# One exponential a tile in the graph attention heads: the maximum of leaky-ReLU's branches taken before it

## The edit

The exponential grows with its argument, so the larger of the two exponentials is the exponential of the larger argument. Both arguments are top + slope g and something more: (1 - slope)g in the first, (slope - 1)f in the second. TensorE now spreads the row (slope - 1)f alone (`below`), from the same three bf16 parts, right after g's row; ScalarE moves it to SBUF once a head (`below_out`). For each tile VectorE computes max(below, (1 - slope)g) + top in one operation (`summed`), reading `top` from its bank, and ScalarE takes one exponential of it in place, with slope g as its bias. The bank of `below` is free after its drain, where that of `low` was held until the head's last tile. The wait for a free slot of `exp_b` moves from ScalarE to VectorE. A fourth column, (1 - slope)g, is kept beside f, g and slope g, so that the products of those columns grow by one column each. `fs_t` moves from `low_b` into a part of `ht_all`.

```diff
-        V0, V3 = H0 + 4, F + 4
-        w0_sb = sb("w0_sb", [P, KF, H0 + 3])
+        V0, V3 = H0 + 5, F + 5
+        w0_sb = sb("w0_sb", [P, KF, H0 + 4])
...
-        wo3_sb = sb("wo3_sb", [P, H3 * KF, F + 3])
+        wo3_sb = sb("wo3_sb", [P, H3 * KF, F + 4])
...
-        low_b = sb("low_b", [P, KF, N])
-        fs_t = low_b
+        below_b = sb("below_b", [P, N])
+        fs_t = ht_all[:, KF:2 * KF, :]
...
-        fg_b = sb("fg_b", [P, T, 3 * H3])
+        fg_b = sb("fg_b", [P, T, 4 * H3])
...
-            fills["back", ("g3", h)] = [("g", 1 + h)]
-            fills["back", ("fb", h)] = [("top", 1 + h), ("low", 1 + h)]
+            fills["back", ("g3", h)] = [("g", 1 + h), ("below", 1 + h)]
+            fills["back", ("fb", h)] = [("top", 1 + h)]
...
-        held_until = {("top", 0): ("ab0", T - 1), ("low", 0): ("ab0", T - 1)}
+        held_until = {("top", 0): ("ab0", T - 1)}
...
-            held_until["top", 1 + h] = held_until["low", 1 + h] = ("ab", h, T - 1)
+            held_until["top", 1 + h] = ("ab", h, T - 1)
...
                 s = stream_and_slope(idx)[0]
-                pool.wait_ge(*after(b, sig.value("larger_" + s, (idx, j))))
+                pool.wait_ge(*after(b, sig.value("exp_" + s, (idx, j))))
                 pool.tensor_tensor(high_exp(idx, j).bitcast(I32), high_exp(idx, j).bitcast(I32), edge_t[:, j, :], ALU.mult)\
...
-            def spread_f(b, idx):
-                s = stream_and_slope(idx)[0]
-                first = min(idx, 1) if idx <= H3 else idx
-                for key, columns in ((("top", idx), [top_f[:, idx, :]]),
-                                     (("low", idx), [top_f[:, idx, :], *[part[:, idx, :] for part in f_parts]])):
-                    for count in highest(b, *free(b, key), sig.value("top_f_" + s, idx), *([sig.value("f_part_" + s, (first,
-                                         2))] if key[0] == "low" else ())):
-                        pe.wait_ge(*count)
-                    spread(bank(key), columns).then_inc(filled(key), 1)
+            def spread_below(b, idx):
+                s, key = stream_and_slope(idx)[0], ("below", idx)
+                for count in highest(b, *free(b, key), sig.value("f_part_" + s, (min(idx, 1) if idx <= H3 else idx, 2))):
+                    pe.wait_ge(*count)
+                spread(bank(key), [part[:, idx, :] for part in f_parts]).then_inc(filled(key), 1)
+
+            def spread_top(b, idx):
+                s, key = stream_and_slope(idx)[0], ("top", idx)
+                for count in highest(b, *free(b, key), sig.value("top_f_" + s, idx)):
+                    pe.wait_ge(*count)
+                spread(bank(key), [top_f[:, idx, :]]).then_inc(filled(key), 1)
...
                     spread_g(b, 1 + h)
+                    spread_below(b, 1 + h)
                     yield "fb", h
-                    spread_f(b, 1 + h)
+                    spread_top(b, 1 + h)
...
+            def below_out(b, idx):
+
+
+                if idx == 0:
+                    needed = [product_of(("sum", G1 - 1), -1), sig.value("with_b2", 1, -1)]
+                else:
+                    needed = [moved(("top", idx - 1)) if idx > 1 else moved(("top", H3 + 1), -1)]
+                drain(b, ("below", idx), below_row(idx), needed=needed)
+
...
-                if j == 0:
-
-                    for count in highest(b, product_of(("top", idx)), product_of(("low", idx)), *([product_of(("sum",
-                                         G1 - 1), -1), sig.value("with_b2", 1, -1)] if idx == 0 else ())):
-                        act.wait_ge(*count)
-                held = (idx - 1) * T + j - SLOTS
-                if idx and held >= 0:
-                    act.wait_ge(*after(b, product_of(("a3", held // T, T - 1))))
-                act.activation(high_exp(idx, j), bank(("top", idx))[:], ACT.Exp, bias=f_and_g(idx)[1][:, j:j + 1])\
-                    .then_inc(emptied(("top", idx)) if j == T - 1 else sig.raised("high_exp_" + s, (idx, j)), 1)
-                if j >= 2:
-                    act.wait_ge(*after(b, sig.value("larger_" + s, (idx, j - 2))))
-                act.activation(low_exp(idx, j), bank(("low", idx))[:], ACT.Exp, bias=f_and_g(idx)[2][:, j:j + 1])\
-                    .then_inc(emptied(("low", idx)) if j == T - 1 else sig.raised("low_exp_" + s, (idx, j)), 1)
+                act.wait_ge(*after(b, moved(("top", idx)) if j == T - 1 else sig.value("summed_" + s, (idx, j))))
+                act.activation(high_exp(idx, j), high_exp(idx, j), ACT.Exp, bias=f_and_g(idx)[2][:, j:j + 1])\
+                    .then_inc(sig.raised("exp_" + s, (idx, j)), 1)
...
-                          src=bank(key)[:, 0:2 * (H0 + 3)].rearrange("p (t n) -> p t n", n=H0 + 3))
+                          src=bank(key)[:, 0:2 * (H0 + 4)].rearrange("p (t n) -> p t n", n=H0 + 4))
+                yield "fb0"
+                below_out(b, 0)
...
+                    yield "g3", h
+                    below_out(b, 1 + h)
...
-                dve.tensor_scalar(w0_sb[:, :, H0 + 2], w0_sb[:, :, H0 + 1], SLOPE_0, None, ALU.mult).then_inc(constants, 1)
+                dve.tensor_scalar(w0_sb[:, :, H0 + 2], w0_sb[:, :, H0 + 1], SLOPE_0, None, ALU.mult)
+                dve.tensor_scalar(w0_sb[:, :, H0 + 3], w0_sb[:, :, H0 + 1], 1 - SLOPE_0, None, ALU.mult).then_inc(constants, 1)
...
-            def larger(b, idx, j):
+            def summed(b, idx, j):
...
-                dve.wait_ge(*after(b, moved(("low", idx)) if j == T - 1 else sig.value("low_exp_" + s, (idx, j))))
-                dve.tensor_tensor(high_exp(idx, j), high_exp(idx, j), low_exp(idx, j), ALU.max)\
-                   .then_inc(sig.raised("larger_" + s, (idx, j)), 1)
+                if j == 0:
+                    for count in highest(b, product_of(("top", idx)), moved(("below", idx))):
+                        dve.wait_ge(*count)
+                held = (idx - 1) * T + j - SLOTS
+                if idx and held >= 0:
+                    dve.wait_ge(*after(b, product_of(("a3", held // T, T - 1))))
+                dve.scalar_tensor_tensor(high_exp(idx, j), below_row(idx), f_and_g(idx)[3][:, j:j + 1], bank(("top", idx))[:],
+                                         ALU.max, ALU.add)\
+                   .then_inc(emptied(("top", idx)) if j == T - 1 else sig.raised("summed_" + s, (idx, j)), 1)
...
                     yield "ab0", j
-                    larger(b, 0, j)
+                    summed(b, 0, j)
```

More of the change, by code:

```diff
@@ L124, in gat_mix_program @@
         rows = {n: sb(n + "_bc", [P, F]) for n in ("bo", "b2", "fb2", "gamma", "beta")}
-        wa = sb("wa", [P, KF, 3 * H3])
-        wa_hi, wa_lo = sb("wa_hi", [P, KF, 3 * H3], F32R), sb("wa_lo", [P, KF, 3 * H3], F32R)
+        wa = sb("wa", [P, KF, 4 * H3])
+        wa_hi, wa_lo = sb("wa_hi", [P, KF, 4 * H3], F32R), sb("wa_lo", [P, KF, 4 * H3], F32R)
         split = {}
@@ L181, in gat_mix_program @@
         adj_i = exp_b[:, SLOTS - T:SLOTS, :].bitcast(I32)
-        given = {"wq": h_sb[:, 0:2, :], "wk": h_sb[:, 2:4, :], "wv": low_b[:, 0, :].rearrange("p (k n) -> p k n", n=F),
+        given = {"wq": h_sb[:, 0:2, :], "wk": h_sb[:, 2:4, :], "wv": below_b[:].rearrange("p (k n) -> p k n", n=F),
                  "w2": xbb[:].rearrange("p a n -> p (a n)").rearrange("p (k n) -> p k n", n=2 * F),
@@ L225, in gat_mix_program @@
         assert not any(left.values()), left
-        fills = {("pre", "g0"): [("g", 0)], ("pre", "fb0"): [("top", 0), ("low", 0)], ("mid", "v"): ["v0", "v1"],
+        fills = {("pre", "g0"): [("g", 0)], ("pre", "fb0"): [("below", 0), ("top", 0)], ("mid", "v"): ["v0", "v1"],
                  ("back", "fg"): ["fg"]}
@@ L332, in f_and_g, with below_row @@
             if idx == 0:
-                return [vals_0[:, :, H0 + 1 + i] for i in range(3)]
+                return [vals_0[:, :, H0 + 1 + i] for i in range(4)]
             if idx <= H3:
-                return [fg_b[:, :, i * H3 + idx - 1] for i in range(3)]
-            return [vals_b[:, H3 % 2, :, F + 1 + i] for i in range(3)]
+                return [fg_b[:, :, i * H3 + idx - 1] for i in range(4)]
+            return [vals_b[:, H3 % 2, :, F + 1 + i] for i in range(4)]
         def high_exp(idx, j):
             return exp_a[:, j, :] if idx == 0 else exp_b[:, ((idx - 1) * T + j) % SLOTS, :]
-        def low_exp(idx, j):
-            return exp_a[:, T + j % 2, :] if idx == 0 else low_b[:, j % 2, :]
+        def below_row(idx):
+            return exp_a[:, T, :] if idx == 0 else below_b[:]
         def exp1(g, t, hh):
@@ L658, in pre_stream @@
                         for k in range(KF):
-                            last = pe.matmul(bank(key)[:, i * (H0 + 3):(i + 1) * (H0 + 3)], x0_t[:, k, t * P:(t + 1) * P],
+                            last = pe.matmul(bank(key)[:, i * (H0 + 4):(i + 1) * (H0 + 4)], x0_t[:, k, t * P:(t + 1) * P],
                                              w0_sb[:, k, :], start=k == 0, stop=k == KF - 1)
@@ L664, in pre_stream @@
                 yield "fb0"
```

(19 more changed lines are left out.)

## The program it belongs to

```python
Wh = x @ W
f1, f2 = Wh @ a[:O], Wh @ a[O:]
e = f1[:, None] + f2[None, :]
e = jnp.where(e > 0, e, slope * e)
e = jnp.where(adj > 0, e, NEG_INF)
attn = jax.nn.softmax(e, axis=-1)
out = attn @ Wh
```

## The kernel as it stood

| what | value |
|---|---|
| median time | 3,022.41 us |
| span of the profiled execution | 3,022.6 us |
| TensorE products, busy | 2,654.9 us (88%) |
| TensorE weight loads, busy | 1,957.3 us (65%) |
| VectorE busy | 2,060.8 us (68%) |
| ScalarE busy | 1,224.7 us (41%) |
| GpSimd busy | 824.6 us (27%) |
| weighted products waiting for GpSimd's mask, first layer | 27.6 us |
| their weight loads waiting for it, fourth and first layer | 129.5 and 35.1 us |
| drain of a 128 x 512 bank to SBUF by ScalarE (L858) | 616 ns |

### Profiler output for the unedited kernel

The page is one execution under the profiler, slowest core; times in us unless marked ns, Lnnn a source line. Parts: engine busy times, 40 slices in busy tenths (PEclk is TensorE's granted clock), DMA queues, the critical chain, the costliest instruction groups (busy, mean ns, idle before and its releaser), DMA issues.

```text
span 3022.6 us, 47320 instructions
## 1 busy us (share of the span) xinstructions
PE 2654.9 (88%) x17446; PEld 1957.3 (65%) x17540; DVE 2060.8 (68%) x5487; ACT 1224.7 (41%) x2273; POOL 824.6 (27%) x641
## 2 busy tenths in 40 slices
PE   5789899898989989899898989989899898989976
PEld 4366757666576766667667576666667666576664
DVE  5685876848577584866858577584866758577463
ACT  1234353443524434353443525334353434435341
POOL 1031422313232231422323132231423323132231
PEclk8799999998999999899998999989999999999987
DMA  4000000000000000000000000000000000000000
GB/s 134 2 13 1 22 1 15 8 8 15 1 15 8 15 8 1 22 1 15 8 15 8 1 15 8 15 8 1 22 1 15 8 15 8 1 8 8 1 8 7
DMA packets 29763, 36.73 MB, mean 12 GB/s; under 512 B 2272, under 2 KB 23648, under 8 KB 29536
## 3 DMA queue, kind: packets, MB, share of 16 engines
q1 hardware_dynamic: 29536, 33.69, 3.6%
HBM read 25.30 MB, written 8.39 MB: 11 GB/s over the span
## 4 chain that ended last, share of the span: by engine, by line
PE 56%; DVE 25%; issue 8%; ACT 6%; POOL 5%; DMA 0%; DVEq 0%; another core or an unknown queue 0%; SPq 0%; POOLq 0%; ACTq 0%
PE bank L619 13%; PE bank L576 8%; PE bank L820 7%; DVE bank L1138 5%; PE bank L703 4%; POOL exp_b L494 4%; PE bank L709 4%; PE bank L686 3%; PE bank L693 3%; PE bank L570 3%; PE bank L591 3%; DVE exp_b L1126 3%; PE bank L829 2%; PE bank L747 2%; DVE o_t L1189 2%
## 5 line engine op out<-in xcount | busy, mean ns | idle before, releaser
L619 PE MATMUL bank<-vals_b,exp_b 128*128 128x257 f32 x2560 | 683.5, 414 | 89.9 <-POOL exp_b L494 79.3
L494 POOL TENSOR_TENSOR exp_b<-exp_b,edge_t 128x512 int32<-128x512 int32 x320 | 454.5, 1435 | 1071.4 <-DVE exp_b L1126 1071.4
L619 PEld LDWEIGHTS bank<-vals_b,exp_b 128*128 128x128 f32 x2560 | 496.9, 204 | 253.8 <-POOL exp_b L494 129.5
L963 ACT ACTIVATE h_sb<-bank,rden_g_b 128x256 f32<-128x256 f32 x320 | 151.6, 474 | 709.6 <-DVE rden_g_b L1304 709.5
L1138 DVE CUSTOM_DVE_ANT_0 bank<-bank,edge_bias 128x512 f32<-128x512 f32 x512 | 338.4, 722 | 23.5 <-PE bank L637 21.8
L1113 DVE CUSTOM_DVE_ANT_0 picked<-bank,edge_bias 128x512 bf16<-128x512 f32 x384 | 241.4, 682 | 104.6 <-PE bank L591 104.4
L1126 DVE TENSOR_TENSOR exp_b<-exp_b,low_b 128x512 f32<-128x512 f32 x320 | 259.0, 832 | 74.9 <-ACT low_b L879 74.5
L911 ACT ACTIVATE exp_a<-bank 128x512 f32<-128x512 f32 x512 | 263.9, 608 | 95.5 <-remote 52.7
L858 ACT ACTIVATE vals_b<-bank 128x512 f32<-128x512 f32 (+1 forms) x192 | 100.8, 536 | 466.0 <-PE bank L820 280.8
L482 POOL TENSOR_TENSOR rstd_a<-var_eps_a,neg_half 128x4 f32<-128x4 f32 x48 | 51.2, 1067 | 763.4 <-DVE var_eps_a L1079 763.4
L820 PE MATMUL bank<-wo_sb,ht_all 128*128 128x259 f32 x1024 | 233.6, 383 | 0.8 <-ACT ht_all L858 0.8
(11 more groups left out here) (185 smaller groups left out, 5255.8 us busy)
## 6 DMA issues: line engine op xcount, KB each, us to landing
x_t<-in_x_t SPq DMA_DIRECT2D x16, 512.0 KB, 3.6
xa<-in_x SPq DMA_DIRECT2D x16, 512.0 KB, 3.7
out<-h_sb SPq DMA_DIRECT2D x16, 512.0 KB, 2.9
exp_b<-in_adj SPq DMA_DIRECT2D x1, 1024.0 KB, 7.3
edge_t<-in_adj_t SPq DMA_DIRECT2D x1, 1024.0 KB, 9.6
wo_sb<-in_L_gnn_W_out SPq DMA_DIRECT2D x1, 1024.0 KB, 8.6
ht_all<-in_L_gnn_W_heads SPq DMA_DIRECT2D x2, 512.0 KB, 7.5
ht_all<-in_L_gnn_a_heads SPq DMA_DIRECT2D x4, 256.0 KB, 7.4
```

Of the source, the lines that this page charges most:

```text
L494: pool.tensor_tensor(high_exp(idx, j).bitcast(I32), high_exp(idx, j).bitcast(I32), edge_t[:, j, :], ALU.mult)\
L619: last = pe.matmul(bank(key)[:, i * width:(i + 1) * width], high_exp(idx, c)[:, t * P:(t + 1) * P], vals[:, c, 0:width], start=c == 0, sto ...
```

## On the chip

The edit hardly moved the run time (-0.39%).

The kernel after the change takes 3,011.16 us (median of 4 runs, 3,009.88 to 3,014.69), the kernel before, beside it, 3,023.93 us (4 runs). The ratio is 0.9961 with a 95% interval of 0.9947 to 0.9975: faster by 0.4%, some 12 us. The forecast was 48 us. The profiled execution of after spans 3,008.1 us, 14.5 us less than that of before.

What follows compares the result with a forecast made beforehand. The prediction took TensorE as the bound, with VectorE close behind. It summed 9 us (VectorE), 19 us (TensorE) and 20 us (latency) to 48 us, so 2,975 us, range 2,940 to 3,018 us.

Steps and rivals of the forecast that it cites:

- the sentence on how the change could lose: ScalarE's exponentials behind a late VectorE stop the drains freeing TensorE's banks; 1 us in most of 96 heads, about 3,060 us; slower 0.13.
- ScalarE's saving: One of two exponentials a tile goes, 96 drains come: 210 us less work, but ScalarE is busy for only 41%.
- TensorE's saving: Four of 20 spreading products a head go: 23 us over 96 heads, nearly all on the bounding engine, counted as 19 us.
- the chain of before: The chain that ended last in the kernel before: 56% PE, 25% DVE, 6% ACT and 5% POOL.
- VectorE's saving: The maximum, 832 ns, becomes a three-operand operation of about 746 ns: 35 us less over 384 tiles, counted as 9 us.
- A quarter: VectorE's share of the chain, by which its 35 us of saved work were cut to about 9 us.
- Latency into the products: About 1.5 us a head less between row maxima and first weighted product, recovering part of TensorE's waits: 20 us.
- the fifth taken: Share of TensorE's 107 us wait for the mask counted as recovered, 20 us, since GpSimd's pace sets the later tiles.

## Looking back

### Why the prediction was right or wrong

The prediction said 2,975 us, 48 us faster, in a range of 2,940 to 3,018. Measured were 3,011.16 us: the direction was right and the time lies in the range, but the gain was 12 us, a quarter.

**The main cause of the small gain** is a round trip between ScalarE and VectorE. Since the change ScalarE's exponential waits for VectorE's sum, and in two of the six heads VectorE stands in its fixed order behind work that waits for ScalarE. With the exponentials of just these two heads (the fourth layer's second and fourth) taken one step later on ScalarE, and nothing else changed, the kernel took 2,914.37 us, 97 us less, 3.5% below the kernel before (ratio 0.9652, 0.9638 to 0.9665). The same kind of wait put alone into the kernel before, in one head, cost 33 us (3,053.71 us). So with these two heads reordered the change is worth 105 to 110 us, and without that 12. Not tried is the same later order in the kernel before: if ScalarE's order there leaves something on the table as well, a part of the 97 us is not the round trips'.

**The step that failed** is the sentence on how the change could lose. It said that the time could come to some 3,060 us. It named the mechanism (ScalarE's exponentials behind VectorE in fixed order, its drains late, TensorE's banks not free) and kept it out of the sum, as a risk of 1 us in most heads. It was no risk: the merged order shows in the program alone that VectorE's ELU steps, which wait for ScalarE, stand between a head's sums. ScalarE's waits for the new sum came to 420.4 us, TensorE's score products waited 62.7 us for ScalarE in place of 0.5, and the loss was some 6 us a graph in two heads. In the other four no loss was shown: making the exponentials later there as well cost 52 us (2,966.46 us).

**ScalarE's saving "buys little by itself", 0 us in the sum.** Wrong in size. With the second exponential cut to one column in the kernel before, and all else left, the kernel took 2,976.10 us, 43 us less than the runs of before beside it. ScalarE is busy for 41% only, but each exponential stands in a tile's latency and ahead of ScalarE's other work. A low mean share said nothing about that. Through which wait the 43 us come stays open: the weighted products waited 83.2 us for the mask after 79.3, and the score products 0.5 us for ScalarE in both.

**TensorE's saving, 19 us.** The size of the work was right (23.1 us of busy time went) and its effect wrong: leaving out the four products a head in the kernel before gave 3,021.07 us against 3,021.76. Only in the 2,914 us kernel do they count in full: putting them back gave 2,937.74 us, 23 us more. The share of TensorE in the chain of before (56%) was taken for the worth of its time at a clock that stays. But the granted clock fell from some 0.940 to 0.933 when the products were left out of the kernel before, and stayed at some 0.958 in the 2,914 us kernel. By the estimate from the two levels the lower clock eats up to 27 us, all of the saving; that waits for VectorE hide a part of it is not ruled out.

**VectorE's saving, 9 us.** The operation fell from 848 ns (832 and 931 ns in its two groups) to some 740 ns on average, 41 us where 35 were forecast, and for a reason that the forecast didn't see. The maximum read two operands in SBUF and met GpSimd's mask there: its median was 686 ns, and single ones took up to 1,776. The sum reads one operand from a bank and took at most 750 ns. Giving the sum two SBUF operands in the 2,914 us kernel cost 96 us (3,010.40 us), about what VectorE's busy time grew by (94 us, 85 of it in the sums), with GpSimd's masks slower too. A quarter was too small a factor for VectorE's time at this place in that kernel. It is no factor for all of VectorE's time: with the later order in all six heads VectorE was busy for 45 us less than with two, and the kernel took 52 us more. What VectorE's time is worth in the kernel before was not measured.

**Latency into the products, 20 us.** TensorE's wait for the mask fell by 52 us (79.3 to 26.9) and that of its weight loads from 129.5 to 51.8, more than the fifth taken. In the kernel as changed these came back as waits for score banks (0.5 to 62.7 us), so the term can't be parted from the round trip. Spreading the row below again behind the maximum's and holding its bank as before made the kernel after 67 us slower (3,077.95 us), so the early spread and the early release are worth much together.

The terms don't add: alone in the kernel before, TensorE's part gave 0 and ScalarE's 43 us; the parts together, with the order put right, gave some 105. The loss also has a share in TensorE's clock. The mean granted clock was 0.940 in the changed kernel and 0.957 in the one with two heads later. With the two levels of 1.2 and 2.4 GHz that is (1 - 0.940)/0.5 = 12% of 3,008.1 us, 361 us, at the lower level against 8.6% of 2,908.6, 250 us. If TensorE worked through all of the 111 us between them, half would be lost to the clock; so at most 55 of the 97 us are its doing, set off by the waits. Behind the wait of 3.64 us in the fourth head the same 40 products took 7.14 us where they took 4.40 with two heads later; 2.74 us in each of 16 graphs would be 44 us (an estimate). All products of the run together were busy for 21 us less (2,631.8 to 2,610.4, with 94 products missing from the first trace). So some 20 to 45 of the 97 us are products at the lower clock, and the rest is idle time.

### What to carry to other kernels

When a change reverses which of two in-order engines comes first in a step, look at what stands between the steps in both orders: any work that goes the other way between the same two engines makes a loop, and its price is paid by a third engine whose buffers are freed behind it. It can be cured by order alone, on the late engine and in the places where the loop closes, and not everywhere, since a later start costs elsewhere. And look at the granted clock before a saving on TensorE is called hidden: the same 384 products were worth 0 and 8 us where the clock fell without them, and 23 us where it stayed.

### What the runs showed of the hardware

VectorE's 128x512 operation with two fp32 operands in SBUF took 745 ns in the median and up to 1,779 ns while GpSimd's mask, which reads two operands in SBUF, ran beside it; with one operand in PSUM none took over 750 ns, and the mask fell from 1,365 to 1,277 ns in the mean. The extra 1.03 us is less than one mask. A sum that started 0.08 us behind a mask took 1.74 us and ended 0.55 us behind it; a maximum of the kernel before, 0.17 us behind its mask, took 1.64 us and ended 0.54 us behind it. So the one waits for the other to end. The Trainium skill says so in "SBUF — State Buffer", section "SBUF: two separate sides": the port pair that VectorE and GpSimd share is an exclusive lock, held for the whole instruction, and a VectorE operation with two SBUF inputs takes it against a GpSimd operation that reads SBUF. The traces agree. By that page a VectorE operation in a two-port mode takes the pair too: the ELU step with one SBUF operand (128x256, median 294 ns) took 1,099 ns at most in the kernel after, beside a mask, which fits but was not tried by itself.

TensorE's granted clock fell to the 1.2 GHz level (0.50) in a wait of 3.64 us, was still there 6 us after it with TensorE at work, was back at 1.00 in the microsecond after that, and stayed at 1.00 where that wait was 0.66 us. The Trainium skill, "TensorE: Matmul & The Clock Gate", "Part 1: The HAM clock gate (the "warmup" mystery)", has the low clock as the idle state that activity releases; the windows agree. In a kernel with a busy share of 87% this nearly doubled the price of the wait: 2.98 us longer idle, and 2.74 us more for the 40 products behind it.
